# A block of gated linear attention and a dense mixture of experts: chunk 0 of x loaded as bf16 by GpSimd's queue, and the rstd row broadcast in bf16

### Which function is being tuned?

```python
# x: (8, 2048, 1024) float32; per core one sequence of 2048 tokens, DIM = 1024
def layernorm(x, eps=1e-5):
    m, v = x.mean(-1), x.var(-1)
    return (x - m) / sqrt(v + eps)

# 1. attention layer: x = x + attn(layernorm(x))
h = rmsnorm(z) ; qkva = h @ w_qkva.T          # z = layernorm(x), w_qkva: (3072, 1024)
q, kv, a = split(qkva, 3) ; a = sigmoid(a)
y_t = a_t * y_{t-1} + kv_t                    # a scan over the tokens
attn = q * y

# 2. experts, all 8 used for each token: x = x + ffn(layernorm(x))
gate = softmax(z @ Wg + bg)                   # z = layernorm(x), 8 gates
h_e = relu(z @ W1[e] + b1[e])                 # 1024 -> 128
ffn = sum_e gate_e * (h_e @ W2[e] + b2[e])    # 128 -> 1024
```

### What was edited?

It does two things. For chunk 0, x is now loaded twice, as for the other chunks: once as float32 in one transfer by SyncE's queue, and once as bf16 in two halves by GpSimd's queue, ahead of the weights in the same queue. The conversions by ScalarE are gone; what waited for them waits for the two halves. And the root of all norms is written as bf16, in a second row of `rows_bf`, and broadcast with a bf16 matmul by `ones_bf` in place of a float32 one by `ones_f`. The broadcast of the softmax's inverse (`emitDtail`) stays in float32.

```diff
-        rows = sb("rows", [1, 6 * TC], F32)
+        rows = sb("rows", [1, 5 * TC], F32)
-        rows_bf = sb("rows_bf", [1, TC], BF16)
+        rows_bf = sb("rows_bf", [1, 2 * TC], BF16)
...
@@ run_preamble
-                sync.dma_start(out=x_sb[:, 0:4, :],
-                               in_=xT_v[:, 0:4, 0:TC]).then_inc(s_ldxh.h, 16)
-                sync.dma_start(out=x_sb[:, 4:8, :],
-                               in_=xT_v[:, 4:8, 0:TC]).then_inc(s_ldx.h, 16)
+                sync.dma_start(out=x_sb[:], in_=xT_v[:, :, 0:TC]).then_inc(s_ldx.h, 16)
...
             def _pre_gp(gpsimd):
+                gpsimd.dma_start(out=xbf[:, 0:4, :],
+                                 in_=xT_v[:, 0:4, 0:TC]).then_inc(s_ldxh.h, 16)
+                gpsimd.dma_start(out=xbf[:, 4:8, :],
+                                 in_=xT_v[:, 4:8, 0:TC]).then_inc(s_ldxb.h, 16)
                 for g, lo in ((1, 1024), (2, 2048), (0, 0)):
                     gpsimd.dma_start(out=wq_bf[:, :, lo:lo + 1024],
                                      in_=wqT_v[:, :, lo:lo + 1024]).then_inc(s_wq[g].h, 16)
...
@@ emit_rows
-                ii = scalar.activation(row(R_R), row(R_INV), AF.Sqrt)
+                ii = scalar.activation(rowbf(1), row(R_INV), AF.Sqrt)
...
@@ emitS1, chunk 0 (emitSq alike, with its two AF.Copy conversions taken out)
                         if k < 4:
-                            tensor.wait_ge(s_act.h, K["cast_h"])
+                            tensor.wait_ge(s_ldxh.h, K["ld_xbf_h"])
                         else:
-                            tensor.wait_ge(s_act.h, K["cast_f"])
+                            tensor.wait_ge(s_ldxb.h, K["ld_xbf"])
...
@@ emitRep1
-                tensor.matmul(ps_q[:, 0, :], ones_f[0:1, :], row(R_R),
+                tensor.matmul(ps_q[:, 0, :], ones_bf[0:1, :], rowbf(1),
                               start=True, stop=True)
...
@@ emitRep2
-                tensor.matmul(ps_rep[:, 0, :], ones_f[0:1, :], row(R_R),
+                tensor.matmul(ps_rep[:, 0, :], ones_bf[0:1, :], rowbf(1),
                               start=True, stop=True)
...
@@ run_schedule
-            emitSq(0)
             emitS1(0)
+            emitSq(0)
...
-                vector.wait_ge(s_act.h, ck[0]["cast_f"])
+                vector.wait_ge(s_ldxb.h, ck[0]["ld_xbf"])
```

More of the change, by code:

```diff
@@ L90, in row @@
             return rows[0:1, i * TC:(i + 1) * TC]
-        R_M, R_R, R_T0, R_S2, R_INV, R_GI = 0, 1, 2, 3, 4, 5
+        R_M, R_T0, R_S2, R_INV, R_GI = 0, 1, 2, 3, 4
         def rowbf(i):
@@ L158, in run_preamble @@
             s_ldx.n += 16
-            s_ldxh.n += 16
             if state["counting"]:
@@ L162, in run_preamble @@
                 ck[0]["ld_x"] = s_ldx.n
-                G["ld_xh"] = s_ldxh.n
             def _pre_gp(gpsimd):
+                gpsimd.dma_start(out=xbf[:, 0:4, :],
+                                 in_=xT_v[:, 0:4, 0:TC]).then_inc(s_ldxh.h, 16)
+                gpsimd.dma_start(out=xbf[:, 4:8, :],
+                                 in_=xT_v[:, 4:8, 0:TC]).then_inc(s_ldxb.h, 16)
                 for g, lo in ((1, 1024), (2, 2048), (0, 0)):
@@ L174, in run_preamble @@
             on("gpsimd", _pre_gp)
+            s_ldxb.n += 16
+            s_ldxh.n += 16
             for g in range(3):
@@ L178, in run_preamble @@
             if state["counting"]:
+                ck[0]["ld_xbf_h"] = s_ldxh.n
+                ck[0]["ld_xbf"] = s_ldxb.n
                 G["ld_w"] = s_ldw.n
@@ L294, in _sq0 @@
                 def _sq0(scalar):
[L295 to L298, removed]
+                    scalar.wait_ge(s_ldxh.h, K["ld_xbf_h"])
                     s_act.inc(scalar.activation(xsq[:, 0:4, :], xbf[:, 0:4, :],
                                                 AF.Square))
[L301 to L304, removed]
+                    scalar.wait_ge(s_ldxb.h, K["ld_xbf"])
                     ii = scalar.activation(xsq[:, 4:8, :], xbf[:, 4:8, :],
@@ L309, in emitSq @@
                 if state["counting"]:
-                    K["cast_h"] = s_act.n - 3
-                    K["act_sq0h"] = s_act.n - 2
-                    K["cast_f"] = s_act.n - 1
+                    K["act_sq0h"] = s_act.n - 1
                 rec(K, "act_sq0", s_act)
@@ L508, in _x2 @@
                         gpsimd.wait_ge(s_ldx.h, K["ld_x"])
-                        if c == 0:
-                            gpsimd.wait_ge(s_ldxh.h, G["ld_xh"])
                     if j == 0 and c > 1:
@@ L867, in run_schedule @@
         def run_schedule():
+            emitS1(0)
             emitSq(0)
-            emitS1(0)
             emitS2(0)
```

### What does the profiler show before the change?

The page is one execution under the profiler, slowest core; times in us unless marked ns, Lnnn a source line. Parts: engine busy times, 40 slices in busy tenths (PEclk is TensorE's granted clock), DMA queues, the critical chain, the costliest instruction groups (busy, mean ns, idle before and its releaser), DMA issues.

```text
span 513.1 us, 4772 instructions; the slowest of 8 cores (499.5 to 513.1 us)
## 1 busy us (share of the span) xinstructions
PE 407.1 (79%) x1540; PEld 149.3 (29%) x1540; DVE 236.8 (46%) x356; ACT 118.0 (23%) x181; POOL 100.5 (20%) x74
## 2 busy tenths in 40 slices
PE   0135799715889999769989998689989998888893
PEld 0001344201223443213323443123323443233231
DVE  0048643436376434516466433537465443683221
ACT  0322010720223103500223114500233015402200
POOL 4000012305600023009000124028000113050000
PEclk9995799976789999968979999859879999999887
DMA  7999990190000000730400000900400000004004
GB/s 112 221 178 166 154 170 6 60 187 0 0 1 1 0 2 0 191 55 1 165 0 1 1 0 2 232 13 1 164 1 1 1 0 1 1 0 165 1 0 164
DMA packets 17191, 31.01 MB, mean 60 GB/s; under 512 B 640, under 2 KB 3712, under 8 KB 17168
## 3 DMA queue, kind: packets, MB, share of 16 engines
q0 software_dynamic: 8528, 13.93, 17.5%
q1 hardware_dynamic: 8640, 16.79, 10.2%
HBM read 36.25 MB, written 8.39 MB: 87 GB/s over the span
## 4 chain that ended last, share of the span: by engine, by line
PE 66%; DMA 15%; DVE 11%; issue 3%; ACT 3%; SPq 0%; DVEq 0%; ACTq 0%; POOL 0%; POOLq 0%
PE ps_a L439 11%; PE ps_kv L420 11%; PE ps_q L488 11%; DMA xbf<-xT 10%; PE ps_kv L731 8%; PE ps_a L836 6%; DMA x_sb<-xT 5%; DVE rows L232 3%; PE ps_kv L836 3%; PE ps_a L731 3%; PE ps_q L285 2%; PE ps_q L336 2%; PE ps_rep L781 1%; PE ps_a L634 1%; DVE hbf L599 1%
## 5 line engine op out<-in xcount | busy, mean ns | idle before, releaser
L513 POOL TENSOR_TENSOR x_sb<-x_sb,y_sb 128x512 f32<-128x512 f32 x32 | 40.5, 1265 | 268.2 <-DVE y_sb L499 268.1
L420 PE MATMUL ps_kv<-hbf,wq_bf 128*128 128x512 bf16 x256 | 65.8, 385 | 6.1 <-DVE hbf L883 4.4
L439 PE MATMUL ps_a<-hbf,wq_bf 128*128 128x512 bf16 x256 | 61.8, 385 | 2.8 <-DVE wq_bf L196 2.8
L462 DVE TENSOR_TENSOR_SCAN y_sb<-asig,carry,ps_kv 128x512 f32<-128x512 f32 x24 | 30.7, 1280 | 62.5 <-ACT asig L451 62.5
L488 PE MATMUL ps_q<-hbf,wq_bf 128*128 128x512 bf16 x256 | 59.2, 379 | 0.0
L285 PE MATMUL ps_q<-xbf,statc 128*1 128x512 bf16 x32 | 14.4, 625 | 50.0 <-ACT xbf L296 22.1
L451 ACT ACTIVATE asig<-ps_a 128x512 f32<-128x512 f32 x32 | 19.1, 598 | 142.6 <-PE ps_a L439 142.6
L731 PE MATMUL ps_kv<-hbf,w_bf 128*128 128x512 bf16 x192 | 48.8, 408 | 0.0
L420 PEld LDWEIGHTS ps_kv<-hbf,wq_bf 128*128 128x128 bf16 x256 | 25.0, 98 | 43.1 <-issue 16.8
L836 PE MATMUL ps_a<-h1g,w_bf 128*128 128x512 bf16 x128 | 35.2, 424 | 0.0
L439 PEld LDWEIGHTS ps_a<-hbf,wq_bf 128*128 128x128 bf16 x256 | 25.0, 99 | 33.9 <-issue 4.9
(11 more groups left out here) (82 smaller groups left out, 399.1 us busy)
## 6 DMA issues: line engine op xcount, KB each, us to landing
outT<-x_sb SPq DMA_DIRECT2D x4, 2048.0 KB, 6.6
wq_bf<-wqT POOLq DMA_DIRECT2D x3, 2048.0 KB, 35.7
x_sb<-xT SPq DMA_DIRECT2D x3, 2048.0 KB, 14.0
xbf<-xT POOLq DMA_DIRECT2D x3, 1024.0 KB, 16.9
x_sb<-xT SPq DMA_DIRECT2D x2, 1024.0 KB, 20.6
w_bf<-w1p POOLq DMA_DIRECT2D x1, 2048.0 KB, 60.2
w_bf<-w2p POOLq DMA_DIRECT2D x1, 2048.0 KB, 71.2
wg_bf<-wgp POOLq DMA_DIRECT2D x1, 256.0 KB, 71.3
```

What stands on the lines that cost most here:

```text
L420: ii = tensor.matmul(ps_kv[:, j % 2, :], wq_bf[:, k, (8 + j) * 128:(9 + j) * 128], hbf[:, k, :], start=(k == 0), stop=(k == KC - 1))
L439: ii = tensor.matmul(ps_a[:, j % 2, :], wq_bf[:, k, (16 + j) * 128:(17 + j) * 128], hbf[:, k, :], start=(k == 0), stop=(k == KC - 1))
L462: s_dve.inc(vector.tensor_tensor_scan(y_sb[:, j, :], asig[:, j % 2, :], ps_kv[:, j % 2, :], init, ALU.mult, ALU.add))
L513: ii = gpsimd.tensor_tensor(x2buf(c)[:, j, :], x_sb[:, j, :], y_sb[:, j, :], ALU.add)
```

### What were the times without the change?

| | before |
|---|---|
| time, median of 2 runs | 516.94 us (516.8 to 517.08) |
| time of the profiled execution | 514.59 us |
| its span on the slowest core | 513.1 us (the 8 cores: 499.5 to 513.1) |
| TensorE matmuls, busy | 407.1 us, 79% |
| VectorE / ScalarE / GpSimd, busy | 46% / 23% / 20% |
| mean granted TensorE clock of that core | 0.891 |
| GpSimd's queue (software_dynamic) | 13.93 MB |
| SyncE's queue (hardware_dynamic) | 16.79 MB |

### Did it help?

Change in run time: -0.68%.

| | before | after |
|---|---|---|
| time, median | 516.27 us (13 runs) | 512.17 us (14 runs) |
| ratio, 95% interval | | 0.9932 (0.9915 to 0.9948) |
| profiled execution, its span | 514.59, 513.1 us | 512.24, 510.7 us |
| TensorE matmuls, busy | 407.1 us | 392.7 us |
| mean granted TensorE clock, that core | 0.891 | 0.898 |

The kernel is 3.5 us faster, with 2.7 to 4.4 us as its interval (516.27 times 1 minus the ratio and its bounds). Medians given beside a ratio are of all executions; everything else (ratios, intervals, and the times of the three measurements that have no ratio, with what stands beside them) leaves out executions on which the cores of one die ran at a lower clock, which for these three leaves one or two.

A forecast was written before the change was run, and what follows sets the result against it. The prediction took weight transfers through GpSimd's full queue to bound the start, and nearly always busy TensorE to bound the broadcast stretches. 516.9 + 2.8 (start) - 8.1 (broadcasts) = 511.6, say 512 us; range 506.5 to 517.5.

The forecast's parts named there:

- The start costs, although x is ready earlier: Kernel start: x ready some 8 us earlier, but 1.05 MB ahead of the weights delays them; costs about 2.8 us.
- the late landing: GpSimd's queue at the start: 1.05 MB more takes 6.2 us, so wq's third part lands near 57.4 us.
- The third kv group: TensorE at the start: waits for the first scan behind the fold, starts near 62.0 us, 1.3 us later.
- The loss to the lower clock behind the pause: TensorE at the third kv group: idle before it, so 1.5 us added for a lower clock.
- Four broadcasts of the second norm give 1.27 us each: Second norm's rstd broadcasts: one bf16 pass for two float32 passes saves 1.27 us in each of four.
- Three broadcasts of the first norm give 1.0 us each: First norm's rstd broadcasts: three save 1.0 us each, counted whole; that of chunk 0 is hidden by the weights.

The follow-up runs named there:

- the three measurements that have no ratio: Kernel before plus second copy of chunk 0's x, twice: 517.01 and 518.52, then 520.80 us; changed kernel, float32 x sent after wq's third part: 505.80 us.
- the start alone: Kernel before with only the second copy of chunk 0's x, broadcasts float32; 517.01 and 518.52 us, then 520.80 us when repeated.
- fold moved: Changed kernel with VectorE folding gamma into the third part of wq behind the first two scans, transfers untouched; 505.71 us, ratio 0.9806.

### Why was the prediction right?

The predicted 512 us, a little faster and under 2%, was what came: 512.17 us, ratio 0.9932 to before. The main cause: TensorE no longer makes two float32 passes to broadcast the rstd row of the second norm. That gave 5.0 us over the four chunks, from the broadcast to the scores (the gate's matmuls), and more behind it, and with the bf16 broadcasts alone the kernel took 509.65 us (ratio 0.9898). The other half, the second copy of x, took part of it back: by its traces the first q matmuls came 3.9 us late.

The number was met better than the change was. The prediction's sum is a gain of 5.3 us (516.9 to 511.6); measured were 3.5 us (2.7 to 4.4). The two came to the same 512 us partly because the kernel before was counted at 516.9 us and measured at 516.27, and partly because two errors were made good by something the prediction did not name. That is luck.

- *The start costs, although x is ready earlier.* Right, and for the reason given. Of its sum, the late landing held: forecast 57.4 us, and the multiplication of gamma into the third part of wq, which waits for it, started at 58.0 us as a mean of the 8 cores. The third kv group (eight matmuls of one block of kv features) was forecast 1.3 us late and came 2.0 us late. The loss to the lower clock behind the pause was put at 1.5 us, a figure that no row stood behind, and was 1.9 us (the third kv and a groups took 5.3 us where before they took 3.5). Together 3.9 us against 2.8 forecast at the first q group; at the last matmul the start alone was 2.9 and 3.5 us late in two profiles, and the mean span of its 8 cores was 2.7 us longer over three executions, so in the whole the 2.8 us fit. That VectorE's order, the first scan behind that multiplication, carries this cost was shown by moving the multiplication behind two scans: 505.71 us, with the part landing as late as ever.
- *Four broadcasts of the second norm give 1.27 us each.* Right in sum, 5.0 us against 5.1, but not in its shares: 1.2, 1.8, 1.1 and 0.9 us. Where TensorE had its full clock the two passes cost less than the mean duration says (587 ns each), and where it had half the clock they cost more, and the slow stretch lasted longer behind them.
- *Three broadcasts of the first norm give 1.0 us each, since TensorE is in use nearly all the time there.* This step failed. It took the busy share of a stretch for a place on the path. At that point TensorE waits, for the h1g product of VectorE, which waits for a relu, which stands behind the root; the broadcast runs beside that chain. In chunk 1, from the reciprocal to the matmul behind the broadcast, it is 6.00 us before and 6.01 us after. In chunks 2 and 3 that matmul came 0.4 us earlier, but TensorE's pause had grown, and the matmuls behind it ran at a granted clock of 0.71 and 0.70 instead of 0.78 and 0.74 and took 0.87 and 0.49 us longer. Over the three stretches nothing was gained: 59.6 us before, 60.3 after. With only the first norm's broadcasts in bf16 the kernel took 514.02 us, ratio 0.9969 (0.9937 to 1.0001), where chunk 0 and 3.0 us on top would have made 0.992; 3.0 us alone, 0.9942, the ratio does not exclude, so this step is judged by the traces.
- *Why the sum was still met.* Without the 3.0 us that were not there, and with 3.9 us in place of 2.8 for the start, the gain would have been 1.2 us; it was 3.5 us by the ratio and 2.8 us at the last matmul of the two profiles. About 0.9 us came in the expert stage of chunk 3, behind the last broadcast: from the softmax's inverse to the first output group 17.8 us before, 16.9 after and 16.7 with the broadcasts alone (means of 8 cores). This stage's length goes with the granted clock over it, on every core of these profiles: 15.9 us at 1.00, about 17.5 at 0.90, about 18.7 at 0.82. Before, no core had 1.00 and two had 0.82; after, three had 1.00 and none 0.82. Why the clock held on these three was not found. The first q group's lateness also shrank, as said, by 0.7 to 1.4 us up to the last matmul with the start alone. These two together, 1.6 to 2.3 us, are of the size of what is missing (1.6 us by the profiles, 2.3 by the ratio). But the mean span of single executions of the kernel before scatters over 4.7 us, so this is an account that fits and not one that was shown.

### What carries over to other kernels?

A transfer put ahead in a full queue moves every later one back by its bytes, so look for the last of them that someone needs, not for the first that comes early; here x was ready sooner and the q weights 7.0 us later (landed at 57.9 us against 50.9, means of 8 cores). When an engine works in program order, ask what stands behind the instruction that will now wait, and move it in front: the multiplication that had cost nothing for as long as it was not waiting was worth 6.5 us. And a matmul made shorter gains only where nothing else ends later at the next instruction: read the wait in front of that one, not the engine's busy share. Where it doesn't gain, its time becomes a pause, and here the matmuls behind the longer pause ran at a lower clock.

### What did the runs show of the hardware?

- A float32 matmul of 1x512 by a row of ones took two passes, each 587 ns at the full clock and 1217 ns at most at half, against 372 and about 600 ns for the one pass in bf16.
- The clock behind a pause cost time of its own. Behind 8.5 us without work the granted clock was 0.50, and eight matmuls took 3.57 us, against 1.89 before; with a pause of 2.5 us (fold moved) the granted clock of the first q group behind it was 0.69, and it took 2.63 us.
- A queue that converts float32 to bf16 moved about 165 GB/s, counted as bf16, for as long as it ran alone on its core, with all 8 cores at it, and 1.05 MB more ahead in it made the weights land later by 5.8 us (second part of wq, 38.5 to 44.3, means of 8 cores) to 7.0 us (third part, 50.9 to 57.9, and W2, 76.1 to 83.1); 2.1 MB of SyncE's plain transfer, moved behind, gave 7.7 us.
